# Triangular inverses in 16-row blocks instead of 32-row blocks, in an eight-core decoder kernel

## What was changed

The diagonal blocks that are inverted by columns have 16 rows now. The chain works on `pair`, two 16 x 16 blocks of each 32 x 32 one at once, with 14 columns instead of 30. What lies beneath (the lower left 16 x 16 block of each 32) is zeroed by `apart` and made by two new steps on TensorE, `low` and `high`, 32 products a step on the four 32 x 32 tiles of the diagonal, with `keep_low` and `join_high` on ScalarE between and behind them. `left` (ScalarE) copies the left 16 columns into `D_.nb`; `again` (VectorE, for each lane) transposes the joined 32-row inverse for `first`, which waits for it.

`gather` (ScalarE, four copies a lane) collects the diagonal bands in one tile, so that `spread` and `placed` are one transpose over 128 partitions each. `zeros` moves to ScalarE; four steps `units` there put unit matrices beside the kept products. Three tiles of 4 KB a partition are added. All four strings of `MERGE` are new: lanes start with 0 instead of 1, the second half's taps stand among `n.0`, `p.0` and the columns, the first half's taps among the gates, all of `n.1` and `p.1` directly behind `turned.0`, `add_x.0` of lane 0 ahead of the last columns of the second half, and ScalarE's `scale_out` behind `pT` of lane 2 in the cross attention. The last `ba`, which opens the gates, has one `v_ps` ahead of it on TensorE instead of two `v_ps` and two `z_ps`.

```diff
-                  "first.0 second.0 solve0.0 carry.0 solve1.0 output.0 turn_h.0 out.0 v_ps.1 z_ps.1 "
+                  "low.0 high.0 first.0 second.0 solve0.0 carry.0 solve1.0 output.0 turn_h.0 out.0 v_ps.1 z_ps.1 "
...
-GATES, COLUMNS = 24, range(1, 31)
+GATES, COLUMNS = 24, range(1, 15)
...
-    D_.x, D_.prod = late("x", [128, 32, 32]), late("prod", [128, 240])
+    D_.x, D_.prod = late("x", [128, 2, 528]), late("prod", [128, 112])
+    D_.blocks, D_.nt, D_.ql = keep("delta_blocks", [128, B * 8, 32]), keep("delta_nt", [128, B * 8, 32]), keep("delta_ql", [128, B * 8, 32])
...
+        def low(h):
+            def step(b):
+                pe.wait_ge(*st.done("vector", "p.1", b))
                 if h:
                     pe.wait_ge(*st.done("scalar", "silu_z.1", b))
                 pe.wait_ge(*inverse.done("vector", f"turned.{h}"))
+                for i in range(8):
+                    for q in range(4):
+                        rows = slice(32 * q, 32 * q + 32)
+                        mm = nc.tensor.matmul(T.ps[b][rows, 16 * i:16 * i + 16], D_.n[h][rows, b, i, rows], D_.xc[rows, 8 * b + i, 0:16],
+                                              start=True, stop=True)
...
+        def high(h):
+            def step(b):
+                pe.wait_ge(*inverse.done("vector", f"placed.{h}"))
+                pe.wait_ge(*st.done("scalar", f"keep_low.{h}", b))
+                if h:
+                    pe.wait_ge(*st.done("vector", "add_x.0", b))
+                for i in range(8):
+                    for q in range(4):
+                        rows = slice(32 * q, 32 * q + 32)
+                        mm = nc.tensor.matmul(T.ps[b][rows, 512 + 16 * i:528 + 16 * i], D_.ql[rows, 8 * b + i, :], D_.nt[rows, 8 * b + i, 16:32],
+                                              start=True, stop=True)
...
+        def first(h):
+            def step(b):
+                pe.wait_ge(*st.done("vector", f"again.{h}", b))
...
+        def gather(h):
...
+                for q in range(4):
+                    rows = slice(32 * q, 32 * q + 32)
+                    mm = nc.scalar.activation(head(D_.blocks, b)[rows, :, :], D_.n[h][rows, b, :, rows], ACT.Copy)
...
+        def keep_low(h):
...
+                nc.scalar.activation(head(D_.ql, b)[:, :, 0:16], T.ps[b][:, 0:128].rearrange("p (i n) -> p i n", n=16), ACT.Copy).then_inc(st.scalar[b], 1)
...
+        def join_high(h):
...
+                for q in range(4):
+                    rows, at = slice(32 * q, 32 * q + 32), 32 * (q % 2) + 16
+                    mm = nc.scalar.activation(head(D_.nb, b)[rows, :, at:at + 16], T.ps[b][rows, 512:640].rearrange("p (i n) -> p i n", n=16), ACT.Copy)
...
+        def again(h):
+            def step(b):
+                dve.wait_ge(*st.done("scalar", f"join_high.{h}", b))
+                dve.wait_ge(*inverse.done("scalar", f"left.{h}"))
+                nc.vector.transpose(head(D_.xc, b), head(D_.nb, b)[:, :, 0:32]).then_inc(st.vector[b], 1)
...
+        def left(h):
...
+                for q in range(4):
+                    mm = nc.scalar.activation(D_.nb[band(q), :, 32 * (q % 2):32 * (q % 2) + 16], D_.nt[band(q), :, 0:16], ACT.Copy)
...
-                for q in range(4):
-                    mm = nc.vector.transpose(x[band(q), :, :], D_.n[h][band(q), :, :, band(q)].rearrange("p l i t -> p t l i"))
-                mm.then_inc(st.vector[0], 1)
+                nc.vector.transpose(x, D_.blocks[:, :, :].rearrange("p i t -> p t i")).then_inc(st.vector[0], 1)
...
         def product(h, k):
-            rows, columns = 31 - k, k
+            rows, columns = 15 - k, k
...
+                nc.vector.tensor_tensor(prod(rows, columns), pair[:, :, k + 1:16, k:k + 1].to_broadcast([128, 2, rows, columns]),
+                                        pair[:, :, k:k + 1, 0:k].to_broadcast([128, 2, rows, columns]), ALU.mult).then_inc(st.vector[0], 1)
...
-                for q in range(4):
-                    mm = nc.vector.transpose(D_.nb[band(q), :, 32 * (q % 2):32 * (q % 2) + 32].rearrange("p i t -> p t i"), x[band(q), :, :])
-                mm.then_inc(st.vector[0], 1)
+                nc.vector.transpose(D_.nt[:, :, :].rearrange("p i t -> p t i"), x).then_inc(st.vector[0], 1)
```

More of the change, by code:

```diff
@@ L70 @@
              "vector": " ".join(f"tap{k}.{c}" for c in range(8) for k in (2, 1, 0))},
-    "inverse": {"vector": " ".join(f"spread.{h} diagonal.{h} " + " ".join(f"product.{h}.{k} update.{h}.{k}" for k in COLUMNS)
-                                   + f" turned.{h}" + ("" if h else " zeros") + f" placed.{h}" for h in HALVES)},
+    "inverse": {"vector": " ".join(f"spread.{h} diagonal.{h} apart.{h} " + " ".join(f"product.{h}.{k} update.{h}.{k}" for k in COLUMNS)
+                                   + f" turned.{h} placed.{h}" for h in HALVES),
+                "scalar": "units.0 units.1 units.2 units.3 zeros left.0 left.1"},
     "sizes": {"scalar": " ".join(f"size.{k}" for k in range(9))},
@@ L975, in tensor @@
         for h in HALVES:
-            steps |= {f"v_ps.{h}": v_ps(h), f"z_ps.{h}": z_ps(h), f"gram.{h}": gram(h), f"keys.{h}": keys(h), f"first.{h}": first(h),
+            steps |= {f"v_ps.{h}": v_ps(h), f"z_ps.{h}": z_ps(h), f"gram.{h}": gram(h), f"keys.{h}": keys(h),
+                      f"low.{h}": low(h), f"high.{h}": high(h), f"first.{h}": first(h),
                       f"second.{h}": second(h), f"solve0.{h}": solve0(h), f"carry.{h}": carry(h), f"solve1.{h}": solve1(h),
@@ L1048, in scalar @@
         for h in HALVES:
-            steps |= {f"silu_v.{h}": silu_v(h), f"silu_z.{h}": silu_z(h), f"decay.{h}": decay(h), f"keep_q.{h}": keep_q(h), f"join.{h}": join(h),
+            steps |= {f"silu_v.{h}": silu_v(h), f"silu_z.{h}": silu_z(h), f"decay.{h}": decay(h), f"gather.{h}": gather(h),
+                      f"keep_low.{h}": keep_low(h), f"join_high.{h}": join_high(h), f"keep_q.{h}": keep_q(h), f"join.{h}": join(h),
                       f"keep_u0.{h}": keep_u(0, h), f"keep_u1.{h}": keep_u(1, h), f"square.{h}": square(h), f"keep_hT.{h}": keep_hT(h)}
@@ L1265, in inverse_chain, with scalar, units, step @@
 def inverse_chain(nc, A, T):
[L1267 to L1268 removed]
+    st, D_, delta, context = T.stages["inverse"], T.delta, T.stages["delta"], T.stages["context"]
+    x = D_.x[:, :, :].rearrange("p u n -> p (u n)")[:, 0:1024].rearrange("p (t s) -> p t s", s=32)
+    pair = D_.x[:, :, 0:512].rearrange("p u (t s) -> p u t s", s=32)
     band = lambda q: slice(32 * q, 32 * q + 32)
+    prod = lambda rows, columns: D_.prod[:, 0:2 * rows * columns].rearrange("p (u t s) -> p u t s", u=2, s=columns)
+    def scalar(act):
+        def units(q):
+            def step():
+                act.wait_ge(*T.ident_in)
+                nc.scalar.activation(D_.ql[band(q), :, 16:32], T.ident[band(q), 32 * q + 16:32 * q + 32].unsqueeze(1).to_broadcast([32, B * 8, 16]),
+                                     ACT.Copy).then_inc(st.scalar[0], 1)
+            return step
+        def zeros():
+            for b in range(B):
+                act.wait_ge(*context.done("tensor", "tiles.2", b))
+            for q in (1, 3):
+                mm = nc.scalar.activation(D_.nb[band(q), :, 0:32], T.ident[band(q), 0:32].unsqueeze(1).to_broadcast([32, B * 8, 32]), ACT.Copy, scale=0.0)
+            mm.then_inc(st.scalar[0], 1)
+        def left(h):
+            def step():
+                act.wait_ge(*st.done("vector", f"placed.{h}"))
+                if h:
+                    for b in range(B):
+                        act.wait_ge(*delta.done("tensor", "solve1.0", b))
+                for q in range(4):
+                    mm = nc.scalar.activation(D_.nb[band(q), :, 32 * (q % 2):32 * (q % 2) + 16], D_.nt[band(q), :, 0:16], ACT.Copy)
+                mm.then_inc(st.scalar[0], 1)
+            return step
+        return {**{f"units.{q}": units(q) for q in range(4)}, "zeros": zeros, "left.0": left(0), "left.1": left(1)}
     def vector(dve):
```

96 lines of the change are left out of this document (56 added, 40 removed), and 8 rows, old and new, of the table STEPS.

## What the kernel has to compute

```python
def step(Sst, inp):
    q_t, k_t, v_t, g_t, b_t = inp
    Sst = Sst * jnp.exp(g_t)[..., None, None]
    kv = jnp.einsum('bhkv,bhk->bhv', Sst, k_t)
    delta = (v_t - kv) * b_t[..., None]
    Sst = Sst + k_t[..., None] * delta[..., None, :]
    o = jnp.einsum('bhkv,bhk->bhv', Sst, q_t)
    return (Sst, o)
```

## Where the time went without the edit

| | us |
|---|---|
| runs | 404.04, 401.15, 450.74; median 404.04 |
| span of the profiled execution, slowest core (core 5) | 400.4 |
| spans of the other seven cores | 395.1 to 399.2 |
| TensorE busy | 319.9 |
| VectorE busy | 295.7 |
| ScalarE busy | 191.5 |
| GpSimd busy | 102.5 |

### Profiler output for the unedited kernel

The page is one execution under the profiler, slowest core; times in us unless marked ns, Lnnn a source line. Parts: engine busy times, 40 slices in busy tenths (PEclk is TensorE's granted clock), DMA queues, the critical chain, the costliest instruction groups (busy, mean ns, idle before and its releaser), DMA issues.

```text
span 400.4 us, 7208 instructions; the slowest of 8 cores (395.1 to 400.4 us)
## 1 busy us (share of the span) xinstructions
PE 319.9 (80%) x2829; PEld 240.6 (60%) x2829; DVE 295.7 (74%) x693; ACT 191.5 (48%) x391; POOL 102.5 (26%) x100
## 2 busy tenths in 40 slices
PE   2989669988999998952030599999979998899994
PEld 1347447877886743420010259997547985688994
DVE  4799984786568558599999879657994369976653
ACT  1698424659834256821012256113326534669461
POOL 2000456873202007870001050024300264001000
PEclk9999986999999999986556599556999999999998
DMA  6939960000000000000100000000000000000000
GB/s 155 235 83 231 171 216 3 2 3 0 2 0 2 0 2 0 0 0 13 27 0 0 1 2 5 0 2 1 0 2 3 2 2 0 2 2 2 2 7 21
DMA packets 11117, 12.00 MB, mean 30 GB/s; under 512 B 3350, under 2 KB 8774, under 8 KB 11084
## 3 DMA queue, kind: packets, MB, share of 16 engines
q1 hardware_dynamic: 10364, 11.22, 11.4%
q10 hardware_dynamic: 720, 0.33, 0.3%
HBM read 11.27 MB, written 0.27 MB: 29 GB/s over the span
## 4 chain that ended last, share of the span: by engine, by line
PE 51%; DVE 26%; SPq 10%; ACT 5%; DMA 4%; issue 3%; POOL 1%; DVEq 0%; ACTq 0%
SPq L152 10%; PE ps L594 6%; PE ps L952 5%; PE ps L858 4%; DVE delta_x L1302 4%; DVE delta_prod L1292 4%; DMA delta_wout<-in_L_attn_WoutT 4%; PE ps L1532 4%; PE ps L1523 3%; DVE delta_qk L1257 3%; PE ps L878 3%; DVE all_lanes L1098 3%; PE ps L944 2%; PE ps L935 2%; DVE delta_x L1277 2%
## 5 line engine op out<-in xcount | busy, mean ns | idle before, releaser
L196 POOL TENSOR_TENSOR rstd<-spread,minus_half 128x1 f32<-128x1 f32 x24 | 13.4, 560 | 105.2 <-DVE spread L189 105.2
L877 PE MATMUL ps<-delta_causal,identb 128*128 128x512 bf16 x16 | 7.3, 454 | 34.3 <-DVE delta_qk L1257 34.2
L1073 POOL TENSOR_TENSOR delta_norm<-delta_norm,minus_half 128x8 f32<-128x8 f32 x8 | 13.4, 1682 | 70.2 <-DVE delta_norm L1125 70.1
L1066 POOL TENSOR_TENSOR all_lanes<-all_lanes,delta_beta 128x1024 f32<-128x1024 f32 x8 | 15.1, 1896 | 56.4 <-ACT all_lanes L1008 56.4
L858 PE MATMUL ps<-delta_wv,delta_xT 128*128 128x512 f32 x64 | 29.4, 605 | 0.0
L877 PEld LDWEIGHTS ps<-delta_causal,identb 128*128 128x128 bf16 x16 | 1.8, 111 | 42.6 <-issue 42.6
L1098 DVE TENSOR_TENSOR all_lanes<-ps,all_lanes 128x512 f32<-128x512 f32 x32 | 20.1, 684 | 9.5 <-PE ps L889 9.3
L1292 DVE TENSOR_TENSOR delta_prod<-delta_x 128x30 f32<-128x30 f32 (+14 forms) x60 | 21.4, 357 | 2.0
L952 PE MATMUL ps<-all_lanes 128*128 128x64 f32 x128 | 22.1, 350 | 0.1
L1302 DVE TENSOR_TENSOR delta_x<-delta_x,delta_prod 128x30 f32<-128x30 f32 (+14 forms) x60 | 20.6, 343 | 1.8
L952 PEld LDWEIGHTS ps<-all_lanes 128*128 128x128 f32 x128 | 21.2, 262 | 0.5 <-ACT all_lanes L1032 0.2
(11 more groups left out here) (289 smaller groups left out, 903.9 us busy)
## 6 DMA issues: line engine op xcount, KB each, us to landing
delta_wv<-in_L_attn_conv SPq DMA_DIRECT2D x4, 512.0 KB, 16.4
quant_n<-in_L_ffn_expert_w SPq DMA_DIRECT2D x1, 1024.0 KB, 8.2
early_context_wkv<-in_L_xattn_Wkv SPq DMA_DIRECT2D x1, 512.0 KB, 6.0
routed_w<-in_L_ffn_w1T SPq DMA_DIRECT2D x1, 512.0 KB, 5.4
routed_w<-in_L_ffn_w2T SPq DMA_DIRECT2D x1, 512.0 KB, 7.4
routed_w<-in_L_ffn_w3T SPq DMA_DIRECT2D x1, 512.0 KB, 7.5
early_delta_raw<-in_L_attn_WqkvT SPq DMA_DIRECT2D x2, 256.0 KB, 10.5
delta_wqk<-in_L_attn_WqkvT SPq DMA_DIRECT2D x1, 512.0 KB, 16.3
```

## Measured

The kernel now needs 3.7% less time.

The changed kernel takes 387.66 and 388.82 us, 0.9625 of the kernel before (95% interval 0.9524 to 0.9726): 3.8% faster. The median over four runs, 395.9 us, holds two in which one core or all cores of a die ran at a lower clock; such runs are left out of every comparison of times here. The profiled run is the one of 387.66 us, its slowest core is core 5 with a span of 385.7 us. Predicted were 381 us (0.943), and 380 for the span.

A forecast was written before the change was run, and what follows sets the result against it. VectorE was taken to bound the kernel up to the last p.1, TensorE's work behind it. out.0 of lane 0 at 234.4, plus 104.9, 36.6 and 4, gave 380; 1 added, 381 us, range 366 to 395.

The forecast's parts named there:

- What bounds the kernel: Ahead of the last p.1 VectorE alone sets the pace; its end and the TensorE work behind it decide the time.
- VectorE 47 us less: Whole kernel: transposes save 22.4 us, columns 28.2, zeros 1.8; apart adds 1.0 and again 4.4; net 47 us less.
- Up to the gates, 137.1 us: Start to gates: from 144.8, less 2.5 us for scale_out's new place and 5.2 for the earlier last ba.
- To the last p.1: Gates to the end of the last p.1: 67.3 us, ending at 204.4 against 243.2 before.
- over 215: Sign at the last p.1, forecast at 204: if later than 215, the sum of VectorE or GpSimd is wrong.
- To out.0 of lane 0: Last p.1 to out.0 of lane 0: small tiles 7.8, larger steps 19.7 at the lower clock, waits 2.5; 30 us.
- To the end: Behind out.0 of lane 0: 104.9 us as before, 36.6 of added TensorE work, 4 for the clock; 145.6 us.
- The clock stays up: Rival, chance 0.22: a denser queue between 157 and 204 holds the upper clock level; 367 us.
- The longer hand-over shows: Rival, chance 0.25: five more steps between three engines, some 5 us a lane, not covered for two lanes; + 10, 391.
- Small tiles cost what middle ones do: Rival, chance 0.05: low and high records cost 64 ns instead of 18.75, 38 us more behind 204; 418.
- The lower clock lasts: Rival, chance 0.08: in the second half the upper level returns only with the last v_ps.1; 14 us more, 394.

The follow-up runs named there:

- experiment 5: The kernel before, with its old inverse (30 columns a half, four banded transposes), in the changed kernel's order of steps: 422.0 us, ratio 1.041.
- experiment 6: The changed kernel with spread alone put back to four quarter-width transposes read straight from n: one run, 394.4 us.
- experiments 4 and 1: Changed kernel with weight loads held back: 4, routed and delta loads until turn.1 of lane 1, ratio 0.9463; 1, delta loads until turn.0 of lane 2, 379.9 and 383.9 us.
- experiment 8: Wide matmuls added: eight single ones to the changed kernel with all loads held, ratio 0.9650; four in one block to that with the old front order, 382.5 us.

## Looking back

### Why the prediction was right or wrong, step by step

- **What bounds the kernel**: right. VectorE ahead of the last `p.1` decides. Taking 33.7 us out there shortened the way from the gates to the end by 33.1 on core 5 (267.7 to 234.6, experiment 5); putting two times 5.7 back gave 7.3, the first half's in full (experiment 6). TensorE's longest wait for a tap is 2.9 us, where over 10 would have spoken against the whole reading.
- **VectorE 47 us less**: 49.1 by the sum of its durations. The terms hold: transposes 1.93 to 2.13 where 2.03 was taken, columns 14.3 where 13.8 was, `apart` 0.27 for 0.5, `again` 0.45 for 0.55. The steps of one more dimension cost no more than plain ones (190 ns for 28 elements, 194 for 30 in the earlier trace rows). The page's busy time fell by 59.8, since the interleaved taps and columns overlap at their ends.
- **Up to the gates, 137.1 us**: this step failed, by 14 us. Its sum comes out where the stop is small and the clock stays up: 136.5 and 136.8 (experiments 4 and 1). What is missing is a term: in the new order TensorE's next block of instructions comes 10.6 us later on the mean of the cores (43.9 for 33.3), and TensorE stands 1.4 to 8.8 us. Against the core with 136.8, core 5 has 7.7 us more of stop, 5.9 more from the stop to the gates, at a clock of 0.70 for 0.93 from 50 to 75 us, and 0.7 ahead of the stop. The prediction priced 4 us for a front that falls short.
- **To the last p.1**: 65.1 for 67.3. GpSimd's `rows` started 14.3 us after the gates (15.5), the last `beta.0` ended 19.0 later (17.7; three short waits for ScalarE, 0.18, 0.25 and 1.02 us, are in it), `turned` ended 20.4 later (21.8). The test "over 215" was met at 216.2, but by the gates: VectorE's and GpSimd's sums were right.
- **To out.0 of lane 0**: 31.9 for 30. The clock was at the lower level as forecast, 0.50. The 1.2 us for `low` and `high` were too much at the upper level (0.65) but near what they take here, 1.1 a step. `first` and `second` were taken as free of the clock, which they are not: 0.9 a step for 0.6, and there are eight of them where seven were counted, 7.1 us for 4.2. The larger steps took 18.6 for 19.7. The idle 2.7 us for 2.5 have another cause than was thought: 2.4 of them are two stops at the small tiles, told of at the end.
- **To the end**: 137.6 for 145.6. The term for `low` and `high` was mis-sized: eight steps took 5.4 us, not 9.6. The clock was back within the first `v_ps.1`, 4.78 us for 3.60: 1.2 where 4 was put. Idle time of TensorE was 6.7 us for 10. That makes 4.2 + 2.8 + 3.3 = 10.3 less; 2.3 us of work that were not counted stand against it.
- **ScalarE** 218.7 for 226 us.
- **The rivals.** *The clock stays up*: no, 0.50 from 216 to 248, and experiment 8 shows that neither single wide matmuls among the small tiles nor a block of four keeps it. *The longer hand-over shows*: no; behind 205 TensorE is idle for 14 us (14.3 in 205 to 386), within the forecast's 10 to 15. *Small tiles cost what middle ones do*: no, 10.2 ns a record, 17 at the lower level, far from the 44 where it would decide. *The lower clock lasts*: no, 0.98 from 248 on. This rival rests on a misreading: in `before` the upper level did not come back near 250 amid small tiles. On core 5 the level fell at 250.8, amid steps on 64 x 64 tiles (granted clock 1.00 from 245 to 250, 0.50 from 255 to 270), and came back at 278.1, 1.3 us into the first `v_ps.1`. The two passages of the Trainium skill, "TensorEngine Tiling (Array Packing)", can now be set beside the rows. Performance Considerations puts a fixed overhead on every matmul, so that one with a free size of 1 takes as long as one of 60; the traces agree as to columns (0.68 us for 64 records of 32 against 0.65 for 64 of 16), but the price of a record is 10.2 ns with four blocks in turn and 19.4 with two, so the forecast's 1.2 us a step, in whose support it was cited, was too much. Restrictions and Gotchas says that different row tiles can't access one PSUM bank at the same time; here four row groups write one bank in turn, at 10.2 ns a record, and no wait of that kind shows.

### What to carry to other kernels

A new order of instructions is also a new order of instruction fetches: when weights are loaded in the shadow of early work, look at whether an engine stops in the middle of a step with nothing to release it, at the same instruction on all cores, for a time that differs between them. Keeping the old order of the stages that the change does not touch was worth 1.8 points here (0.944 against 0.9625), and holding the loads back in the new order nearly as much (0.946). Small tiles have a price that their records don't show: the time until the next block of instructions is in. And a forecast should be kept as a chain of stretches between named instructions: the total was off by 6 us, its stretches by +14 and -8.

### What the runs showed that was not expected

- **An instruction block can be late.** 16 KB come in one packet, 0.9 us in quiet queues and up to 5.3 in full ones; late ones stop TensorE behind its 209th matmul for 0.6 to 9.4 us, over all runs. A lower clock in the later part of the front goes with up to 6 us more.
- **Small tiles outrun their instructions.** In the changed kernel, core 5, at `low` and `high` of the first half:

```profile
214.33 0.71 PE L919 MATMUL ps<-delta_nt,delta_ql 32*32 32x16 f32 x35 [0.25 <-issue]
215.04 1.80 PE L905 MATMUL ps<-delta_xc,all_lanes 32*32 32x16 f32 x92
218.04 0.57 PE L905 MATMUL ps<-delta_xc,all_lanes 32*32 32x16 f32 x29 [1.20 <-issue]
...
221.40 0.29 PE L919 MATMUL ps<-delta_nt,delta_ql 32*32 32x16 f32 x4 [1.23 <-issue]
```

TensorE stops behind its 1,310th, 1,437th and 1,565th matmul, the last two 128 matmuls (and as many weight loads) apart, and goes on 1.3 to 1.6 us after a 16 KB packet of the instruction queue is in. The packets start at 211.7, 215.5 and 219.1, though the DMA queues carry next to nothing else (from 205 to 225 us five packets in all). The changed kernel loses 1.4 to 4.1 us there on its cores; every kernel with `low` and `high` has such stops on every core, at these counts or a few less; the kernel before and experiment 5 have none. So at 17 ns a record, and at 10 still more, these tiles are used up faster than their instructions come: 128 matmuls in about 3.5 us, 28 ns each. How much shorter the kernel would be without these stops is not shown, as some hide a wait for ScalarE.
- **The lower level with TensorE fully busy.** From 216 to 248 us TensorE works 29.2 of 31.9 us at 0.50, on small and middle tiles; behind the last `p.1` the level came back only with the first `v_ps.1`, in every kernel here.
- **VectorE waits for GpSimd, instruction by instruction.** In the run with the old inverse, while GpSimd does four `beta` steps:

```profile
213.08 0.40 DVE L1292 TENSOR_TENSOR delta_prod<-delta_x 128x234 f32<-128x234 f32 x1
213.52 1.98 DVE L1302 TENSOR_TENSOR delta_x<-delta_x,delta_prod 128x234 f32<-128x234 f32 x1
215.53 1.97 DVE L1292 TENSOR_TENSOR delta_prod<-delta_x 128x228 f32<-128x228 f32 x1
...
219.55 1.96 DVE L1292 TENSOR_TENSOR delta_prod<-delta_x 128x220 f32<-128x220 f32 x1
```

```profile
213.18 8.08 POOL L1066 TENSOR_TENSOR all_lanes<-all_lanes,delta_beta 128x1024 f32<-128x1024 f32 x4 [22.28 <-ACT all_lanes L1008]
```

Each takes 1.97 us in place of 0.40, one GpSimd instruction (8.08 / 4 = 2.0), and 6.3 us are lost. This is most of the 7.5 us that the columns of experiment 5 cost beyond what their durations explain. The Trainium skill, "Trainium Architecture — The Big Picture", What this means for kernel authors, calls the port that the two engines share an exclusive lock; these rows agree.
